# Involution: kernel rows in three strips of 32 partitions, and spreading products that contract over one strip each

**Trace summary.** One profiled execution on the slowest core, in us unless ns is written; L12 is line 12 of the kernel. 1 busy time (PEld: TensorE's weight loads), 2 busy tenths in 40 slices (PEclk: granted clock), 3 DMA queues, 4 the chain that ended last, 5 costly groups with the idle time before them and its releaser, 6 DMA issues. The chain is left out here.

```text
span 17426.8 us, 241397 instructions
## 1 busy us (share of the span) xinstructions
PE 7461.3 (43%) x88554; PEld 4136.0 (24%) x88554; DVE 7713.6 (44%) x12057; ACT 4721.6 (27%) x8158; POOL 9344.7 (54%) x9875
## 2 busy tenths in 40 slices
PE   0179821145122212247899999772122112212216
PEld 0123310123111101123455555331011111101115
DVE  9979566653111111156788888531111111111116
ACT  0123233322001101147656555641011101100104
POOL 0012477777777777770000100157777777777765
PEclk9589855567566656678899999976566556656658
DMA  1011221144222222244211111543222222222227
GB/s 48 0 48 46 66 59 20 20 103 126 57 55 62 62 51 59 61 123 147 68 47 49 49 47 46 159 114 69 51 59 62 58 53 61 62 55 55 62 64 230
DMA packets 945362, 1191.11 MB, mean 68 GB/s; under 512 B 370932, under 2 KB 586068, under 8 KB 925140
## 3 DMA queue, kind: packets, MB, share of 16 engines
q1 hardware_dynamic: 397108, 576.10, 10.4%
q10 hardware_dynamic: 225888, 444.68, 7.5%
q0 software_dynamic: 321600, 158.99, 7.2%
HBM read 655.68 MB, written 523.25 MB: 68 GB/s over the span
## 5 line engine op out<-in xcount | busy, mean ns | idle before, releaser
L1007 POOL DMA_INDIRECT g_got<-table,g_ring x8192 | 7747.1, 946 | 2518.0 <-issue 2487.2
L1310 DVE TENSOR_TENSOR g_z<-g_gs,g_wide 128x512 f32<-128x512 f32 x64 | 44.0, 688 | 5366.3 <-DMA g_gs<-rows 5366.3
L1048 PE MATMUL g_ffn<-g_xn,g_w 128*128 128x512 f32 x1024 | 557.8, 688 | 3969.8 <-ACT g_hid L1062 3942.7
L1048 PE MATMUL g0s_turn<-g_xn,g_w 128*128 128x512 f32 x1024 | 555.8, 687 | 2671.3 <-ACT g0s_ei L1062 2670.1
L1266 ACT ACTIVATE g_wide<-g_z 128x512 f32<-128x512 f32 x64 | 38.5, 601 | 6085.4 <-DVE g_z L1310 6085.4
L573 POOL DMA_INDIRECT m2b_got<-dst,k_blki x256 | 243.9, 953 | 2197.5 <-DVE m2b_le L585 2137.2
L1048 PEld LDWEIGHTS g_ffn<-g_xn,g_w 128*128 128x128 f32 x1024 | 190.8, 215 | 4290.8 <-ACT g_hid L1062 4195.9
L1048 PEld LDWEIGHTS g0s_turn<-g_xn,g_w 128*128 128x128 f32 x1024 | 189.9, 215 | 2991.0 <-ACT g0s_ei L1062 2923.1
L573 POOL DMA_INDIRECT cb_got<-dst,k_blki x256 | 251.4, 982 | 724.2 <-DVE cb_le L585 661.1
L953 POOL DMA_INDIRECT ad<-h_hs,k_start_row x512 | 501.5, 979 | 256.1 <-issue 147.3
L311 DVE TENSOR_TENSOR g0s_keys<-g0s_keys,g_wide 128x1024 f32<-128x1024 f32 (+1 forms) x354 | 460.2, 1300 | 356.2 <-ACT g_wide L449 356.2
(11 more groups left out here) (446 smaller groups left out, 19869.7 us busy)
## 6 DMA issues: line engine op xcount, KB each, us to landing
g_got<-table,g_ring POOLq DMA_INDIRECT x8192
ffn<-g_y ACTq DMA_DIRECT2D x128, 1024.0 KB, 4.9
g_yin<-ffn SPq DMA_DIRECT2D x128, 1024.0 KB, 6.6
rows<-g_got SPq DMA_DIRECT2D x512, 192.0 KB, 1.9
g_gs<-rows ACTq DMA_DIRECT2D x64, 1536.0 KB, 6.3
state<-g_out ACTq DMA_DIRECT2D x64, 1536.0 KB, 5.4
h_x<-x SPq DMA_DIRECT2D x128, 256.0 KB
xn<-h_xn ACTq DMA_DIRECT2D x128, 256.0 KB
```

Source lines behind the costliest of these rows:

```text
L1007: pool.indirect_dma_start(self.got[:,par,k,:],None,self.table,bass.IndirectOffsetOnAxis(ap=self.ring[:,par,k:k+1].bitcast(u32),axis=0)).th ...
L1048: TE.matmul(self.hP[:,f,:],self.w1[:,e,f*P:f*P+P],self.xs[:,par,:],start=True,stop=True).then_inc(self.up,1)
```

**Timings so far.**

- time, median of 3: 17368.49 us
- span of the profiled execution: 17426.8 us
- mean granted TensorE clock over the span: 0.717
- busy, share of the span: PE, DVE, ACT, POOL: 43%, 44%, 27%, 54%

**Computes.**

```python
y = einsum('oc,bchw->bohw', w1, x) + b1            # 128 -> 32 channels
y = depthwise_conv3x3(y, wd, padding=1) + bd
w = einsum('oc,bchw->bohw', w2, y) + b2            # 32 -> 72 = 8 groups x 9 taps
w = w.reshape(B, 8, 3, 3, H, W)
for kh in range(3):
    for kw in range(3):
        out = out + xp[:, :, :, kh:kh+H, kw:kw+W] * w[:, :, kh, kw][:, :, None]
x = x + involution(_ln_c(x))                       # _ln_c: mean and variance over channels
```

**Modification.** The kernel rows are reordered from (group, kh, kw) to (kw, kh, group), with 8 empty rows behind each 24, so that `kern` has 96 rows: one strip of 32 partitions for each column of taps. `kern` was 128 partitions of which 56 held zeros. Each spreading product reads one strip of `kern` and of `picks` instead of all 128 partitions; `picks` shrinks from 128 x 9 x 128 to 96 x 3 x 128. The weights `w2` and `b2` are reordered and padded on the host, `kP` grows from 72 to 96 rows, and the memset of `kern` goes.

```diff
-GK=72
+GK=96
@@ involution
-        picks=r.sb("pick",[P,9,P])
+        picks=r.sb("pick",[GK,3,P])
-        kern=r.sb("kern",[P,2,T])
+        kern=r.sb("kern",[GK,2,T])
@@ spread, on TensorE
                         for k in range(row*3,row*3+3):
+                            strip=slice(32*(k%3),32*(k%3)+32)
                             pe.wait_ge(times,i*9+k+1)
-                            nc.tensor.matmul(eP[k%3][:,:],picks[:,k,:],kern[:,par,:],start=True,stop=True).then_inc(spreadk,1)
+                            nc.tensor.matmul(eP[k%3][:,:],picks[strip,k//3,:],kern[strip,par,:],start=True,stop=True).then_inc(spreadk,1)
@@ add_bias, on ScalarE
-                nc.scalar.activation(kern[0:GK,par,:],kP[:,:],ACT.Identity,bias=bias[:,0:1]).then_inc(biased.sem,1)
+                nc.scalar.activation(kern[:,par,:],kP[:,:],ACT.Identity,bias=bias[:,0:1]).then_inc(biased.sem,1)
@@ start of the stage, on VectorE
-            nc.vector.memset(kern[:,:,:],0.0)
@@ laid_out, on the host
+    strips=lambda v: np.pad(v.reshape(8,3,3,-1).transpose(2,1,0,3),((0,0),(0,1),(0,0),(0,0))).reshape(GK,-1)
-    a["cw2"]=tok(np.tile(i["L0_conv_w2"].T,(3,1)))
+    a["cw2"]=tok(np.tile(strips(i["L0_conv_w2"]).T,(3,1)))
-    a["cb2"]=col(i["L0_conv_b2"])
+    a["cb2"]=tok(strips(i["L0_conv_b2"]))
-    pick=np.zeros((P,9,P),np.float32)
-    for k in range(9):
-        for ch in range(P): pick[(ch//16)*9+k,k,ch]=1
+    pick=np.zeros((GK,3,P),np.float32)
+    for ch in range(P):
+        for kh in range(3):
+            for kw in range(3): pick[kw*32+kh*8+ch//16,kh,ch]=1
```

**Forecast.** The prediction took VectorE to set the involution stage's pace: 17368.5 us less 6 for hidden waits, less 2 at the start, plus 2 for clock losses, about 17362 us, range 17335 to 17435 us.

**Outcome.** Slower: a run takes 0.9% more time than it did.

The changed kernel takes 17523.01 us (median of 4, 17516.62 to 17541.04) against 17368.04 us for the kernel before (median of 4 executions, one more than above): a ratio of 1.009 with a 95% interval of 1.0076 to 1.0104, so about 155 us slower.

The account below looks back on a forecast made before the run.

Parts of the forecast that it names:

- VectorE sets the pace: Involution stage: 18 VectorE instructions 0.60 us apart, a centring, a scaling and boundary count need 13.0 us a tile.
- 0.1 us a tile back for hidden waits: Involution stage: lighter TensorE work gives back 0.1 us per tile of VectorE's hidden waits, 6 us in all.
- A pass over 32 rows takes as long as one over 128: Spreading products: over 32 rows each still streams 512 columns in two passes of about 0.43 us.
- passes of different strips can run side by side: Spreading products: one strip's second pass beside the next's first; 0.43 instead of 0.86 us a product where TensorE has backlog.
- 2 us saved at the start: Kernel start: the memset that goes and the smaller table save 2 us.
- 2 us of clock losses: TensorE's clock: 2 us added to the forecast time for clock losses.
- The way to slower: Rows two and three of each tile: TensorE pauses, its clock falls, about 17480 us; slower by over 0.2% had 0.26.

**Why the prediction was wrong.**

The main cause of the outcome is TensorE's clock. Contracting over 32 rows instead of 128 let the granted clock fall from 0.98 to 0.73 of 2.4 GHz in the involution stage, although the profile has TensorE busy 92 to 96% of it. Behind the spreading products TensorE then formed the next tile's kernel rows (the kP products) mostly at half speed, 4.6 to 5.4 us instead of 2.74, the mean came later by that much, and VectorE stood waiting. The stage grew by about 160 us, of which 151.7 us are VectorE waiting longer for TensorE, and the kernel went from 17368 to 17523 us. With the new layout kept but each product taken over all 96 rows, the clock was 0.97 and the time equal to that of before (ratio 1.0008). With all products reading the same 32 rows (the output differs), so that nothing overlaps and TensorE has no more pauses than before, the clock was 0.76 and the kernel took 17640 us (ratio 1.0146).

Point by point:

- *VectorE sets the pace at about 13 us a tile, so a lighter TensorE brings next to nothing.* Right as long as the clock holds (911 us over 64 tiles is 14.2 us, not 14.3). With strips for only the three products behind the mean, which overlap, and full rows for the other six, the clock stayed at 0.97 in the middle of the stage and the time did not change (1.0005).
- *0.1 us a tile back for hidden waits, 6 us.* Nothing of it was seen: in that same kernel VectorE waited 48.9 us for the mean, against 45.3 us before. So small a gain would lie within the interval of the time (0.9995 to 1.0014).
- *A pass over 32 rows takes as long as one over 128, and passes of different strips can run side by side.* Right: 587 against 590 ns for the shortest. The overlap was larger than said, but in fewer places. Six passes in three strips took 1.13 us instead of 2.74, less than half; the twelve passes that VectorE paces got no shorter (6.46 against 5.99 us). The Trainium skill, "TensorE: Matmul & The Clock Gate", section "Why this matters for your kernels", says that one product over 32 rows takes the time of one over 128 and that products at different row groups run concurrently; the traces agree with both (587 against 590 ns; 1.13 against 2.74 us).
- *2 us saved at the start.* Right: the first spreading product starts 2.1 us earlier.
- *2 us of clock losses.* This is the step that failed: the term came to about 155 us. The sum took the clock of the stage as given as long as TensorE was busy, and slower had a chance of 0.26 beside 0.62 for no change. The clock of 0.98 that it took over was read where all of TensorE's work was over 96 or 128 rows; over 32 rows it was 0.73.
- *The way to slower: TensorE pauses, its clock falls, the ten passes of squeeze, kP and mean take 8.2 us, VectorE waits 2 us in each of 56 tiles, 17480 us.* The chain behind the clock was right: kP took 4.6 to 5.4 us instead of 2.74, and the centring waited in all 56 tiles, 112.6 us more against the 112 forecast. That the two agree so closely is in part luck: only in the first tile of an image does the squeeze stand ahead of kP, so in the others eight passes were slowed, not ten (from kP to the next spreading product 5.4 to 6.9 us instead of 3.4). The forecast lacked the 39 us more that the multiplies wait for their products, half of them in the last image. What makes the clock fall was wrong: not the pauses, but the few rows. Without overlap, twelve passes over 32 rows took 6.17 us without a pause, and the clock fell 1.6 us before their end; twelve over 128 rows took 5.99 us with a short pause, and it held.

The same page of the Trainium skill, section "What's actually happening", has the clock gate follow how busy TensorE has been recently. A reader who takes "busy" for the busy share of the profile would expect 0.97 here; this case's measurement decides, and busy 98% over 32 rows went with 0.76.

What stays open: each pass over 32 rows also has a weight load of 32 rows, and no run told the rows of the weight load from those of the pass. Whether pauses add to the loss where the rows are few is not shown either: with 32 rows the clock was 0.73 with overlap and 0.76 without. Raising the clock while keeping all strips was tried only with an added product of another height (96 rows, 256 columns). That raised it to 0.86, but cost time of its own, and the kernel took 17507 us (ratio 1.0061).

**What to carry to other kernels.**

A product over few rows keeps TensorE as busy in the profile as a tall one, but in this kernel it did not hold TensorE's clock. Before cutting contraction rows, ask what else runs at full height beside it, and what stands right behind it at the speed that is left. Here VectorE paced the products: packing into strips bought nothing, zeros in the idle rows were free, and the missing rows were not. Whether packing pays where TensorE is the bound, no run here shows.

**What the runs showed of the hardware.**

- With spreading products over 96 or 128 rows the granted clock in the middle of the stage (1400 to 1600 us) was 0.97 to 0.98, over 64 rows 0.97, over 32 rows 0.73 to 0.76, at 92 to 98% busy each time. In the one image that had no mean, variance and squeeze between, it was 0.95 with 96 rows, 0.66 with 64, and 0.89 with 96 rows in six and 32 in three of nine products.
- Three float32 products in three strips, six passes, ran in 1.13 us, little more than the 1.02 us of one product's two passes over 128 rows: this fits two passes of a strip behind one another and the strips side by side.
- Changing height seems to cost: with all products in one strip of 32 rows, those behind the mean (128 rows) take 2.84 us instead of 2.74, the squeeze behind them 1.10 instead of 1.02. With a product over 96 rows and 256 columns between products over 32 rows, the two took 1.68 us, 0.39 us more than their passes at full speed; how much of that is the height, and how much the short passes, is not shown.
